# Feed-forward stages: the order of work at a change of batch

## What was changed

The first feed-forward's copying-out (`turned`) and the third and fourth normalising with the remainders (`rest`) now stand ahead of the last chunk's hosted part, on ScalarE and VectorE. On TensorE the first two tiles' transposes go ahead of the last but one down product; the other two stay between the last two down products. Both feed-forwards run this code.

```diff
@@ scalar
                     if b == 0:
                         weight(j + AHEAD)
+                    if j == NJ - 1 and b + 1 < NB:
+                        turned(b + 1)
                     if (b, j) in hosts:
                         tree_leaves(prog, act, share[0] + hosts.index((b, j)))
-                if b + 1 < NB:
-                    turned(b + 1)
@@ vector
                     if b == 0:
                         weight(j + AHEAD)
+                    if j == NJ - 1 and b + 1 < NB:
+                        if NX < TT:
+                            normalise(b + 1, range(NX, TT))
+                        rest(b + 1)
                     if (b, j) in hosts:
                         part = share[0] + hosts.index((b, j))
                         tree_picks(prog, dve, part)
...
-                if b + 1 < NB:
-                    if NX < TT:
-                        normalise(b + 1, range(NX, TT))
-                    rest(b + 1)
@@ tensor
                     if j + 1 < NJ:
                         gate_up(b, j + 1)
+                        if j + 2 == NJ and b + 1 < NB:
+                            turn(b + 1, range(2))
                     elif b + 1 < NB:
-                        turn(b + 1, range(TT))
+                        turn(b + 1, range(2, TT))
                     down(b, j)
```

## The computation

```python
def _layernorm(x, axis=-1, eps=1e-05):
    m = jnp.mean(x, axis=axis, keepdims=True)
    v = jnp.var(x, axis=axis, keepdims=True)
    return (x - m) / jnp.sqrt(v + eps)

def _L0_ffn_ref(x, gate_w, up_w, down_w, gate_s, up_s, down_s):   # 1408 hidden units
    ...
    g = jnp.einsum('th,ih->ti', xf, gate_w) * gate_s
    u = jnp.einsum('th,ih->ti', xf, up_w) * up_s
    hdn = jax.nn.silu(g) * u
    out = jnp.einsum('ti,hi->th', hdn, down_w) * down_s
...
def _L3_ffn_ref(x, lut, gate_idx, up_idx, down_idx):              # 1376 hidden units
    def _ghost_linear(x, idx, lut):
        w = lut[idx]
        return jnp.einsum('bsh,oh->bso', x, w)
    gate = _ghost_linear(x, gate_idx, lut)
    up = _ghost_linear(x, up_idx, lut)
    h = jax.nn.silu(gate) * up
    return _ghost_linear(h, down_idx, lut)
...
x = x + _L0_ffn_ref(_layernorm(x, axis=-1), ...)
...
x = x + _L3_ffn_ref(_layernorm(x, axis=-1), ...)
```

## Where the time went without the edit

| what | before |
|---|---|
| time, median of 3 runs (lowest to highest) | 3510.62 us (3508.13 to 3510.79) |
| span of the profiled execution | 3507.3 us |
| busy share: TensorE, VectorE, ScalarE, GpSimd | 88%, 56%, 37%, 20% |
| granted TensorE clock, 638 to 644, 644 to 650, 650 to 656, 656 to 662 us | 1.00, 0.74, 0.69, 1.00 |
| distance of two matmuls' starts in the last down product of that batch, first ones | 0.42 us (0.23 us in the product before) |
| that down product: first start to the next gate product's start | 651.09 to 655.11 us (12 matmuls) |
| scaling and adding of Y there, VectorE | 652.76 to 658.39 us |

### Profiler output for the unedited kernel

The page is one execution under the profiler, slowest core; times in us unless marked ns, Lnnn a source line. Parts: engine busy times, 40 slices in busy tenths (PEclk is TensorE's granted clock), DMA queues, the critical chain, the costliest instruction groups (busy, mean ns, idle before and its releaser), DMA issues. The chain is left out here.

```text
span 3507.3 us, 50867 instructions
## 1 busy us (share of the span) xinstructions
PE 3093.3 (88%) x19076; PEld 2335.4 (67%) x19076; DVE 1950.4 (56%) x5124; ACT 1294.7 (37%) x2672; POOL 706.4 (20%) x873
## 2 busy tenths in 40 slices
PE   6999899997999995987868875998779999989999
PEld 5777677776667663544646754776367777768887
DVE  5555387776544445323466767665577787752221
ACT  2333265555323323123322225443545555541000
POOL 1111032222101100000016761000033333313222
PEclk8999999998999997789989987999889999999999
DMA  2000031002000003021110011001300000020000
GB/s 88 2 2 2 4 124 31 29 29 79 2 1 1 1 1 123 26 72 59 66 58 4 4 50 49 1 1 34 113 1 1 1 1 1 1 99 13 13 13 13
DMA packets 66456, 106.41 MB, mean 30 GB/s; under 512 B 9379, under 2 KB 30115, under 8 KB 66085
## 3 DMA queue, kind: packets, MB, share of 16 engines
q1 hardware_dynamic: 65798, 103.07, 8.5%
q0 software_dynamic: 416, 0.10, 0.0%
HBM read 90.40 MB, written 12.85 MB: 29 GB/s over the span
## 5 line engine op out<-in xcount | busy, mean ns | idle before, releaser
L402 ACT ACTIVATE tree_value<-tree_bit,table_lut,tree_step 128x256 f32<-128x256 uint8 x496 | 275.4, 595 | 136.2 <-DVE tree_value L416 65.6
L416 DVE COPY_PREDICATED tree_value<-tree_bit,tree_value 128x256 f32<-128x256 uint8 x434 | 237.5, 553 | 135.8 <-ACT tree_value L402 107.3
L805 DVE CUSTOM_DVE_ANT_0 bank<-bank,a_causal 128x384 f32<-128x384 f32 (+3 forms) x512 | 235.3, 522 | 120.3 <-PE bank L921 120.3
L729 ACT ACTIVATE a_PT<-bank 128x512 f32<-128x512 f32 (+1 forms) x384 | 174.4, 527 | 318.1 <-PE bank L934 318.1
L101 PE MATMUL bank<-f_xT_hi,f_w_hi 128*128 128x512 f32 (+1 forms) x704 | 276.0, 392 | 8.1 <-DVE f_w_lo L1219 8.1
L102 PE MATMUL bank<-f_xT_hi,f_w_lo 128*128 128x512 f32 (+1 forms) x704 | 275.7, 392 | 0.0
L103 PE MATMUL bank<-f_xT_lo,f_w_hi 128*128 128x512 f32 (+1 forms) x704 | 275.5, 391 | 0.0
L1143 POOL CAST f_h_hi<-f_sg 128x512 fp32r<-128x512 f32 (+1 forms) x88 | 84.3, 958 | 559.6 <-DVE f_sg L1240 289.0
L1242 DVE TENSOR_TENSOR f_sg<-bank,f_sg 128x512 f32<-128x512 f32 (+1 forms) x44 | 30.4, 691 | 270.4 <-PE bank L103 270.4
L101 PEld LDWEIGHTS bank<-f_xT_hi,f_w_hi 128*128 128x128 f32 (+1 forms) x704 | 132.4, 188 | 37.5 <-issue 8.8
L103 PEld LDWEIGHTS bank<-f_xT_lo,f_w_hi 128*128 128x128 f32 (+1 forms) x704 | 132.3, 188 | 28.9
(11 more groups left out here) (468 smaller groups left out, 8046.4 us busy)
## 6 DMA issues: line engine op xcount, KB each, us to landing
f_w_raw<-in_f_w SPq DMA_DIRECT2D x11, 768.0 KB, 12.7
f_w_raw<-table_w SPq DMA_DIRECT2D x11, 768.0 KB, 11.7
tree_idx<-in_f_idx SPq DMA_DIRECT2D x62, 128.0 KB, 2.1
table_w<-tree_value SPq DMA_DIRECT2D x62, 128.0 KB, 1.7
x_res<-in_x SPq DMA_DIRECT2D x4, 1024.0 KB, 11.0
m_piece<-in_m_wq SPq DMA_DIRECT2D x2, 2048.0 KB, 12.0
m_piece<-in_m_wo SPq DMA_DIRECT2D x2, 2048.0 KB, 8.4
m_piece<-in_m_w_gate SPq DMA_DIRECT2D x2, 2048.0 KB, 11.1
```

What stands on the lines that cost most here:

```text
L402: act.activation(prog.tree_value[(h + to) % 4][:, :], prog.tree_bit[h % 2][0][:, :], ACT.Identity, bias=prog.table_lut[:, 2 * k:2 * k + 1] ...
L416: dve.copy_predicated(prog.tree_value[(h + keep) % 4][:, :], prog.tree_bit[h % 2][bit][:, :], prog.tree_value[(h + other) % 4][:, :]).then ...
L729: act.activation(PT[j][:, g, :], ps[J.bank(key)][:, 0:WIDTH[j]], ACT.Exp, scale=scale).then_inc(J.frees(key), 1)
L805: last = dve.tensor_tensor_reduce(out=ps[J.bank(key)][:, col:col + n], in0=ps[J.bank(key)][:, col:col + n], in1=causal[:, T - n:T], scale= ...
```

## Timing with the edit

| what | before | after |
|---|---|---|
| time, median of 5 runs (lowest to highest) | 3510.62 us (3508.13 to 3511.65) | 3493.87 us (3490.58 to 3500.92) |
| span of the profiled execution | 3507.3 us | 3498.6 us |

The medians are 16.75 us apart. The profiled execution of after took 3500.92 us and was the longest of its five; the others took 3490.58 to 3494.60 us. So the two spans differ by less than the times, and the stage itself has to be read.

What follows compares the result with a forecast made beforehand. VectorE's line at the first feed-forward's three batch changes was taken to limit the gain: of about 23 us lost in gaps most returns as another wait, 6 us are kept, giving 3504.5 us, range 3497 to 3510.

Steps and rivals of the forecast that it cites:

- The gap costs some 7 us, three of them about 23 us.: First feed-forward, changes of batch: TensorE's wait for the third tile plus half clock costs some 7 us each, about 23 together.
- Most of it comes back as another wait.: First feed-forward: TensorE waits instead for the next batch's first gated product, to about 662.8 where it could start at 659.3.
- An idle of 1.6 us: VectorE, second change of batch: the third tile's transposes wait for a down product, leaving VectorE idle some 1.6 us.
- The hosted part: VectorE, second change: the table's part is not removed, runs behind the four remainders, from 647.2 to 654.2.
- Y: VectorE, second change: scaling and adding of Y follows the table's part, 5.6 us as before, ending at about 659.8.
- The second change keeps 1 to 3 us, the third no more, the first 3 to 5.: First feed-forward: gain kept at each change of batch; the first keeps most because VectorE was further behind there, 7.1 us of wait.
- 6 us together: First feed-forward: the total gain forecast from all three changes of batch, 6 us.
- After the statistics VectorE is late again, by some 2 us: First feed-forward, next batch: after the statistics VectorE falls behind once more, by some 2 us.
- The fourth layer's feed-forward: Fourth stage: cannot move, as TensorE waited for such a tile only once, at the start; transpose order costs nothing.
- The other side: Changes of batch: VectorE's idle and ScalarE's later starts lengthen VectorE's chain 2 us each; kernel 3517 us; slower given 0.04.

## Afterwards

### Why the prediction was right in direction and too small

The prediction said 3504.5 us (3497 to 3510), 6 us off; the median measured is 3493.87 us, 3 us under the range's low end. By the ratio it is 13.0 us off, with bounds of 8.8 and 17.2, which makes 3497.6 us, at the range's edge. It gave a gain of over 0.2% a chance of 0.42 and a time within 0.2% one of 0.54; the gain is 0.37%. The direction and the mechanism were right; the share that comes back was put too high.

Two terms are used below. The hosted part is the piece of the last feed-forward's weights that ScalarE and VectorE make behind each chunk. A stretch is TensorE's time from the end of a batch's last gate and up product to the next batch's first down product; the inner parts are the rest of the stage.

- **What caused the gain.** TensorE's standing still at the three changes of batch in the first feed-forward, together with the low clock behind it. With the change the waits for the third tile (15.9 us) are gone, the clock stays at 2.4 GHz, and the stage, from the first change of batch to the last down product, is 14.17 us shorter. What shows it is a kernel in which VectorE does the same work in nearly the same order, the tile comes early, but the copying-out and the remainders stay behind the hosted part: TensorE then waits 12.3 us for those, and only 1.7 of 14.2 us are won.
- **"The gap costs some 7 us, three of them about 23 us."** Right. Without any wait a stretch would take 18.17 us (0.79 + 2.86 + 0.79 + 2.85 + 10.88 us, steps of the changed kernel); before the three took 76.99 us, 22.5 us more. The clock's share shows before in eight transposes of 1.97 instead of 1.03 us and down products of 3.65 to 4.57 instead of 2.72 us, some 7 us together. With harmless transposes in the gap, the tile no earlier, the stage took 6.3 us less.
- **"Most of it comes back as another wait."** This step failed, in size. The wait it named is there: TensorE waits for the next batch's first gated product, which now stands behind the hosted part and Y. But the three stretches exceed 18.17 us by only 7.2 us together, and the inner parts grew by 1.07 us: 8.3 us of 22.5 come back, not 17.
- **Where the size came from.** At the second change I had VectorE start the next batch's first gated product 18.6 us after the last one of the batch; it took 15.41 us (635.42 to 650.83). Three terms were too long. *An idle of 1.6 us* ahead of the third tile's remainder did not come: VectorE was 0.3 us behind TensorE's last gate and up product before, but 1.65 us (633.77 to 635.42) with the change, so at this change the transposes were ready when it wanted them (at the third it waited 0.75 us). *The hosted part* I took as 6.9 to 7.0 us; behind the remainders it took 5.9 us (640.24 to 646.15), since GpSimd's subtraction is over by then. With that subtraction shortened in the old order, two of the part's copies took 1.09 instead of 2.04 us. *Y*, the scaling and adding of the four down banks, I took as 5.6 us, its length with a wait of 0.5 us for TensorE in it; with its data ready it takes 4.8 us (646.05 to 650.83). They sum to 3.5 us, and small steps that were longer leave 3.2 (18.6 less 15.4). These reach TensorE less VectorE's later start of 1.3 us and less 0.35 us by which the gated product and its splitting took longer than the 3.0 us I had put: TensorE came to the first down product 20.4 us after the last gate and up product, where I had 21.9.
- **"The second change keeps 1 to 3 us, the third no more, the first 3 to 5."** Too little again: these stretches shrank by 4.66, 4.54 and 6.04 us. The sum of "6 us together" was also low by its own terms, which allow 5 to 11 us. **"After the statistics VectorE is late again, by some 2 us"**: TensorE saw little of it, as the inner parts grew by 0.39, 0.53 and 0.15 us.
- **The two transposes ahead of a down product.** I gave them no worth of their own. By themselves they bring nothing (0.7 us longer); with all four tiles' transposes put back between the last two down products, and the rest of the change kept, 3.4 of the 14.2 us are lost, as VectorE then waits 1.51 us for the first tile's transposes at the second change.
- **The fourth layer's feed-forward** was rightly left out as a source of gain: one wait of 6.0 us for a tile at its start in both, none at a change of batch. It took 376.1 us, where the old code there took 375.3 to 375.6 us.
- **The other side** (VectorE's line longer at each change, 3517 us) did not come: from one gated product to the next VectorE took 15.41 us where it took 19.51 (641.24 to 660.75), of which 2.4 were a wait for TensorE.

On whole times: the kernel before ran from 3500.80 to 3517.26 us in 25 runs, a spread as wide as the gain. What fixes the cause is the stage in the traces: its inner parts, where nothing changed and nothing waits, sum to 220.31 to 220.34 us in five kernels.

### What to carry to other kernels

Where one engine's list mixes work that another engine is about to need with work that can wait, put all that the other engine needs ahead, down to the last step of its chain; half of the chain ahead only moves the gap (12.3 us of waits in place of 15.9). Price a gap on TensorE with the clock behind it: 15.9 us of standing still cost some 22. When you sum a chain in its new place, take each piece's length without the waits and the neighbours of its old place; here they made 3 us of 18.6.

### What the runs showed of the hardware

- **The clock and the length of the gap.** Behind the waits of 4.1 to 7.1 us before, TensorE worked at a granted clock of 0.50 (1.2 GHz) at first. So it did behind waits of 3.76 us, in the kernel whose remainders stayed late (0.52 in the window behind one), and behind 3.23 us, the shortest such wait, in the kernel with the cut subtraction (eight transposes in 1.84 us, 1.03 at full clock). Behind waits of 1.7 and 2.1 us it stayed at 1.00. So here the same lost time in short pieces was cheaper. The Trainium skill, "TensorE: Matmul & The Clock Gate", Part 1, has an idle engine's clock throttled and activity releasing it; the trace agrees, and the run with the filled gap shows it, at 1.00 throughout.
- **VectorE's predicated copies beside GpSimd's subtraction.** Two copies of 128x256 took 2.04 us while the subtraction (1.28 us) ran, 1.09 us in the same place with the subtraction cut to 0.32 us, and 1.05 us behind the remainders, with none beside them. The Trainium skill, "SBUF — State Buffer", "SBUF: two separate sides", says that VectorE's operations with two inputs in SBUF and GpSimd's that read SBUF take a shared port pair in turns, whoever is first holding it for the whole instruction. The trace agrees: the copy that begins 0.13 us into the subtraction is about 1 us longer.
